# Two mixture-of-experts stages: the down projection in split fp32r products, and routing weights applied by VectorE

## What was changed

The down projection of both stages becomes three fp32r products. Its weights are split in advance into high and low parts, as the others are: ScalarE rounds, GpSimd subtracts. The hidden rows of each block are split as well: VectorE writes them in fp32 (two buffers), ScalarE rounds them to fp32r and GpSimd subtracts that to get the low part (four buffers). The down projection follows three blocks behind instead of two. In stage two VectorE multiplies by the routing weights, reading them from their PSUM bank, so that ScalarE's copy and GpSimd's multiplication are gone; the next spread waits for that multiplication. Some buffers of the two stages share their space, and the second stage's down weights are loaded one step earlier. The core of the diff:

```diff
-    LAG = 2
+    LAG = 3
+    RAW = 2
...
-        parts = sb("parts", [P, 2, 2, blocks, P], F32R, during)
+        parts = sb("parts", [P, 3, 2, blocks, P], F32R, during)
...
-        hid = sb("hid", [P, LAG + 1, W], F32, late)
+        hid = sb("hid", [P, RAW, W], F32, late)
+        hparts = sb("hparts", [P, LAG + 1, 2, W], F32R, late)
...
-        def weigh_hidden(c, i):
-
-            n, m = blocks * c + i, (blocks - shared) * c + i
-            pool.wait_ge(scaled_ready, m + 1)
-            pool.wait_ge(bc_copied, m + 1)
-            after(pool, hid_used, n - LAG)
-            nc.gpsimd.tensor_tensor(hid[:, n % (LAG + 1), :], scaled[:, m % 2, :], bcS[:, m % 2, :],
-                                    ALU.mult).then_inc(hid_weighed, 1)
+        def hidden_low(n):
+
+            pool.wait_ge(hid_high, n + 1)
+            nc.gpsimd.tensor_tensor(hparts[:, n % (LAG + 1), 1, :], hid[:, n % RAW, :],
+                                    hparts[:, n % (LAG + 1), 0, :].bitcast(F32), ALU.subtract).then_inc(hid_low, 1)
...
             for i in range(blocks):
+                if c or i:
+                    hidden_low(blocks * c + i - 1)
                 if more and i == TURN:
                     input_low(c + 1)
-                if not unscaled(i):
-                    weigh_hidden(c, i)
...
                 if piece_ahead(c, i):
+                    if piece_ahead(c, i) == 1:
+                        weight_low(0, range(2, 3))
                     weight_low(piece_ahead(c, i))
...
+        def weigh(c, i):
+
+            n, m = blocks * c + i, (blocks - shared) * c + i
+            dve.wait_ge(bc_full, m + 1)
+            dve.wait_ge(scaled_ready, m + 1)
+            after(dve, hid_low, n - RAW + 1)
+            nc.vector.tensor_tensor(hid[:, n % RAW, :], scaled[:, m % 2, :], bc[:], ALU.mult).then_inc(hid_ready, 1)
+
         def hidden(c, i):
             n = blocks * c + i
+            if i and not unscaled(i - 1):
+                weigh(c, i - 1)
...
-        def weight_high(k):
+        def weight_high(k, kinds=range(3)):
...
-        def weights_copied(c, i):
-            m = FILLS * c + i
-            act.wait_ge(bc_full, m + 1)
-            after(act, hid_weighed, m - 1)
-            nc.scalar.copy(bcS[:, m % 2, :], bc[:]).then_inc(bc_copied, 1)
+        def hidden_high(n):
+            act.wait_ge(hid_ready, n + 1)
+            after(act, hid_used, n - LAG)
+            nc.scalar.copy(hparts[:, n % (LAG + 1), 0, :], hid[:, n % RAW, :]).then_inc(hid_high, 1)
...
                 tanhs(c, i)
+                if c or i:
+                    hidden_high(blocks * c + i - 1)
...
-                after(pe, bc_copied, FILLS * c + f)
+                if FILLS * c + f:
+                    pe.wait_ge(hid_ready, hidden_count(FILLS * c + f - 1))
...
         def down(c, i):
             n = blocks * c + i
-            pe.wait_ge(*hidden_written(n))
+            pe.wait_ge(hid_low, n + 1)
             if i == 0:
                 after(pe, outT_read, c)
-                if c == 0:
-                    pe.wait_ge(weights[2], 16)
-            nc.tensor.matmul(acc[:], Wd[:, i, :], hid[:, n % (LAG + 1), :], start=(i == 0),
-                             stop=(i == blocks - 1)).then_inc(hid_used, 1)
+            if c == 0:
+                pe.wait_ge(w_low, 3 * (i // PIECE) + 3)
+            product(acc[:], 2, i, hparts[:, n % (LAG + 1)], hid_used, i == 0, i == blocks - 1)
...
-                if not unscaled(i):
-                    spread(c, i)
                 if i >= LAG:
                     down(c, i - LAG)
                 elif c:
                     down(c - 1, blocks - LAG + i)
+                if not unscaled(i):
+                    spread(c, i)
```

More of the change, by code:

```diff
@@ L1273, in attention, with experts @@
     return programs, run
-def experts(nc, ctx, X, ident, bank, d, tag, E, blocks, shared, n_scaled, weights_early, ahead, ahead_at, out_dram=None,
-            stored=None):
+def experts(nc, ctx, X, ident, bank, d, tag, E, blocks, shared, n_scaled, weights_early, ahead, ahead_at, kept,
+            out_dram=None, stored=None):
     def sb(name, shape, dt=F32, during=ctx):
@@ L1299, in experts @@
     pairs = E // 2
-    LAG = 2
+    LAG = 3
+    RAW = 2
     PAD = 6
-    Wr = sb("Wr", [P, E])
-    Wg = sb("Wg", [P, blocks, P])
-    Wu = sb("Wu", [P, blocks, P])
+    Wr = Wg = Wu = sel = half = stats = mv = veps = rstd = xn = xnT = xparts = sel_in = None
+    lg = top = match = rep = chosen = diff = th = w2 = ez = cw = split = combT = None
     Wd = parts = None
@@ L1310, in place_weights @@
         Wd = sb("Wd", [P, blocks, P], F32, during)
-        parts = sb("parts", [P, 2, 2, blocks, P], F32R, during)
[L1313 to L1333, removed]
+        parts = sb("parts", [P, 3, 2, blocks, P], F32R, during)
+    def place_router():
+        nonlocal Wr, Wg, Wu, sel, half, stats, mv, veps, rstd, xn, xnT, xparts, sel_in
+        nonlocal lg, top, match, rep, chosen, diff, th, w2, ez, cw, split, combT
+        Wr = sb("Wr", [P, E])
+        if not kept:
+            kept.update(Wg=sb("Wg", [P, blocks, P]), Wu=sb("Wu", [P, blocks, P]), xn=sb("xn", [P, T, D]),
+                        xnT=sb("xnT", [P, 2, W]), xparts=sb("xparts", [P, 2, 2, W], F32R))
+        Wg, Wu = kept["Wg"][:, 0:blocks, :], kept["Wu"][:, 0:blocks, :]
+        xn, xnT, xparts = kept["xn"], kept["xnT"], kept["xparts"]
+        sel = sb("sel", [2 * E, pairs, 2 if n_scaled else 1, P], F32R)
+        half = sb("half", [P, T])
+        stats = sb("stats", [P, T, 6])
+        mv = sb("mv", [P, T, 2])
+        veps = sb("veps", [P, T])
+        rstd = sb("rstd", [P, T])
+        sel_in = xnT[0:2 * E].rearrange("p c w -> p (c w)")
+        lg = sb("lg", [P, T, E + PAD])
+        top = sb("top", [P, T, 8])
+        match = sb("match", [P, T, 8])
+        rep = sb("rep", [P, T, E + PAD])
+        chosen = sb("chosen", [P, T, E])
+        diff = sb("diff", [P, T])
+        th = sb("th", [P, T])
+        w2 = sb("w2", [P, T])
+        ez = sb("ez", [P, T, E])
+        cw = sb("cw", [P, T, E])
+        split = sb("split", [P, T, 2 * E], F32R)
+        combT = sb("combT", [2 * E, 2, W], F32R)
@@ L1335, in experts @@
     misc, route, gate_bank, up_bank, bc, acc = bank[0], bank[1], bank[2:4], bank[4:6], bank[6], bank[7]
-    xs = xsparts = bcS = tanh = gated = scaled = hid = outT = None
+    xs = xsparts = tanh = gated = scaled = hid = hparts = outT = None
     def place_rest(late):
-        nonlocal xs, xsparts, bcS, tanh, gated, scaled, hid, outT
+        nonlocal xs, xsparts, tanh, gated, scaled, hid, hparts, outT
         if not weights_early:
@@ L1346, in place_rest @@
         else:
-            bcS = sb("bcS", [P, 2, W], F32, late)
             scaled = sb("scaled", [P, 2, W], F32, late)
@@ L1361, in experts @@
     w_high, w_low, x_high, x_low = sem("w_high"), sem("w_low"), sem("x_high"), sem("x_low")
-    xs_high, xs_low, bc_copied = sem("xs_high", n_scaled), sem("xs_low", n_scaled), sem("bc_copied", not n_scaled)
+    xs_high, xs_low = sem("xs_high", n_scaled), sem("xs_low", n_scaled)
     chain, split_ready = sem("chain"), sem("split_ready")
@@ L1368, in experts @@
     scaled_ready, hid_ready, hid_used = sem("scaled_ready", not n_scaled), sem("hid_ready"), sem("hid_used")
-    hid_weighed = sem("hid_weighed", not n_scaled)
+    hid_high, hid_low = sem("hid_high"), sem("hid_low")
     outT_read, out_full, x_new = sem("outT_read"), sem("out_full"), sem("x_new")
@@ L1393, in hidden_done, with hidden_count @@
             return scaled_ready, (blocks - shared) * c + i + 1
[L1394 to L1401, removed]
+        return hid_ready, n + 1
+    def hidden_count(m):
+        c, i = m // (blocks - shared), m % (blocks - shared)
+        return blocks * c + i + 1
     def X_chunk(c, t=0, n=T):
@@ L1416, in sync_program @@
         sp.dma_start(Wu[:], d[tag + "Wu"]).then_inc(weights[1], 16)
-        yield
+        if not weights_early:
+            yield
         sp.dma_start(Wd[:], d[tag + "Wd"]).then_inc(weights[2], 16)
+        if weights_early:
+            yield
         if ahead_at["tensor"]:
@@ L1437, in inverse_deviation, with weight_low @@
             nc.gpsimd.tensor_tensor(rstd[:], veps[:], half[:], ALU.pow).then_inc(rstd_ready, 1)
-        def weight_low(k):
+        def weight_low(k, kinds=range(3)):
             piece = slice(PIECE * k, PIECE * k + PIECE)
-            for i, w in enumerate((Wg, Wu)):
-                pool.wait_ge(w_high, 2 * k + i + 1)
+            for i in kinds:
+                w = (Wg, Wu, Wd)[i]
+                pool.wait_ge(w_high, 3 * k + i + 1)
                 nc.gpsimd.tensor_tensor(parts[:, i, 1, piece, :], w[:, piece, :],
@@ L1474, in gpsimd_program @@
         if not weights_early:
-            weight_low(0)
+            weight_low(0, range(2))
         if n_scaled:
@@ L1493, in gpsimd_program @@
                     next(ahead["gpsimd"])
+        hidden_low(blocks * CHUNKS - 1)
     def vector_program(dve):
@@ L1595, in hidden @@
```

(45 more changed lines are left out.)

## The computation

```python
# stage one: 8 experts, hidden 192
h = einsum('nc,ech->neh', xf, W1)
g = einsum('nc,ech->neh', xf, W3)
y = einsum('neh,ehc->nec', silu(h) * g, W2)
out = einsum('nec,ne->nc', y, comb)             # comb: top-2 softmax weights
# stage two: 16 experts, hidden 64, and a shared expert
g = einsum('th,ehm->etm', x, w_gate)
u = einsum('th,ehm->etm', x, w_up)
eo = einsum('etm,emh->eth', silu(g) * u, w_down)
out = einsum('te,eth->th', route, eo) + silu(x @ ws_gate) * (x @ ws_up) @ ws_down
```

## The kernel as it stood

| | before |
|---|---|
| time, median of 3 runs | 724.86 us (717.65 to 726.96) |
| the profiled execution, span | 724.7 us |
| TensorE busy | 649.0 us, 90% |
| VectorE busy | 512.5 us, 71% |
| ScalarE busy | 385.1 us, 53% |
| GpSimd busy | 240.3 us, 33% |
| fp32 down projection, 168 records | 94.5 us |
| three-product matmuls of the gate and the up (stage two and stage one's gate), 360 records | 126.9 us |
| stage one's blocks, first to last | about 253 to 405 us |
| stage two's blocks | about 606 to 720 us |

### Profiler output for the unedited kernel

The page is one execution under the profiler, slowest core; times in us unless marked ns, Lnnn a source line. Parts: engine busy times, 40 slices in busy tenths (PEclk is TensorE's granted clock), DMA queues, the critical chain, the costliest instruction groups (busy, mean ns, idle before and its releaser), DMA issues. The chain is left out here.

```text
span 724.7 us, 11805 instructions
## 1 busy us (share of the span) xinstructions
PE 649.0 (90%) x3584; PEld 410.7 (57%) x3584; DVE 512.5 (71%) x1474; ACT 385.1 (53%) x788; POOL 240.3 (33%) x193
## 2 busy tenths in 40 slices
PE   2879878878879798999999799999999988999997
PEld 2456556556657454545455466666666555565654
DVE  6286786786787678787876577767777664567753
ACT  1556666566566433434335367767677642444442
POOL 5044453453447454323233400000000301444432
PEclk9789999999999879999999999999999985899999
DMA  9889988978998200000000111011310101000000
GB/s 278 258 270 299 324 238 257 291 225 255 283 300 250 85 12 0 2 0 1 0 1 1 37 37 38 13 26 37 111 30 1 30 1 33 1 7 9 15 7 22
DMA packets 88930, 74.05 MB, mean 102 GB/s; under 512 B 4979, under 2 KB 85366, under 8 KB 88870
## 3 DMA queue, kind: packets, MB, share of 16 engines
q1 hardware_dynamic: 88150, 72.71, 33.9%
q0 software_dynamic: 144, 0.52, 0.3%
q10 hardware_dynamic: 576, 0.07, 0.1%
HBM read 34.50 MB, written 30.41 MB: 90 GB/s over the span
## 5 line engine op out<-in xcount | busy, mean ns | idle before, releaser
L1779 PE MATMUL bank<-m_s_xparts,m_s_parts 128*128 128x512 f32 x360 | 126.9, 479 | 1.2 <-PEq L1269 0.9
L259 POOL TENSOR_TENSOR a_Tm<-a_T,a_rowmax 128x512 f32<-128x512 f32 x64 | 95.8, 1497 | 95.4 <-DVE a_rowmax L327 86.6
L1591 DVE SCALAR_TENSOR_TENSOR m_s_gated<-m_s_tanh,bank 128x512 f32<-128x512 f32 x84 | 57.5, 685 | 63.0 <-ACT m_s_tanh L1678 62.9
L876 DVE TENSOR_REDUCE a_nmax<-bank 128x2 f32<-128x512 f32 x128 | 87.7, 696 | 19.1 <-PE bank L1101 17.9
L997 ACT ACTIVATE a_PT<-bank 128x512 f32<-128x512 f32 x128 | 73.5, 611 | 51.6 <-PE bank L1118 51.6
L1678 ACT ACTIVATE m_s_tanh<-bank 128x512 f32<-128x512 f32 x84 | 50.1, 597 | 88.1 <-PE bank L1779 86.7
L1814 PE MATMUL bank<-m_s_hid,m_s_Wd 128*128 128x512 f32 x168 | 94.5, 648 | 0.0
L1779 PEld LDWEIGHTS bank<-m_s_xparts,m_s_parts 128*128 128x128 f32 x360 | 69.2, 199 | 37.7 <-issue 26.8
L327 DVE CUSTOM_DVE_ANT_0 a_T<-bank,a_tr 128x128 f32<-128x128 f32 (+1 forms) x256 | 75.4, 351 | 17.7 <-PE bank L571 16.9
L443 ACT COPY a_qe<-bank 128x512 f32<-128x512 f32 x96 | 54.6, 592 | 36.7 <-PE bank L560 32.2
L1464 POOL TENSOR_TENSOR m_s_hid<-m_s_scaled,m_s_bcS 128x512 f32<-128x512 f32 x32 | 40.8, 1279 | 84.2 <-DVE m_s_scaled L1602 52.5
(11 more groups left out here) (161 smaller groups left out, 1152.7 us busy)
## 6 DMA issues: line engine op xcount, KB each, us to landing
relative_scores<-a_qe SPq DMA_DIRECT2D x32, 512.0 KB, 4.9
a_tr<-relative_scores SPq DMA_DIRECT2D x32, 512.0 KB, 6.4
relative_scores<-a_qe SPq DMA_DIRECT2D x32, 256.0 KB, 4.9
a_tr<-relative_scores SPq DMA_DIRECT2D x32, 256.0 KB, 4.6
a_kmask<-a_kst SPq DMA_DIRECT2D x64, 128.0 KB, 3.9
relative_scores<-a_mask SPq DMA_DIRECT2D x8, 512.0 KB, 7.0
a_ctxT<-in_ctxT_dram SPq DMA_DIRECT2D x16, 128.0 KB, 4.0
out_dram<-X SPq DMA_DIRECT2D x4, 256.0 KB, 2.3
```

Of the source, the lines that this page charges most:

```text
L259: nc.gpsimd.tensor_tensor(Tm[:, g % 2, :, c], T[:, g % 2, :, c], rowmax[:, g % 2, t, :].unsqueeze(2).to_broadcast([P, HH, P * (t + 1)]), A ...
L876: nc.vector.tensor_reduce(nmax[:, g % 2, f // 2, c:c + QUAD + 1:QUAD], score_bank(u, f)[:].rearrange("p (h j) -> p h j", j=S), AX.X, ALU.m ...
L1591: nc.vector.scalar_tensor_tensor(gated[:, n % 2, :], tanh[:, n % 2, :], 1.0, gate_bank[n % 2][:], ALU.add, ALU.mult).then_inc(gated_ready, 1)
L1779: ins = nc.tensor.matmul(to, parts[:, which, wp, i, :], x[:, xp, :], start=(n == 0), stop=(n == 2))
```

## On the chip

Run time went up by 6.3%.

| | before | changed |
|---|---|---|
| time, median | 725.91 us (4 runs) | 769.41 us (4 runs, 765.74 to 775.38) |
| ratio to before | | 1.0629, 95% interval 1.0556 to 1.0702 |
| the profiled execution, span | 724.7 us | 763.8 us |
| TensorE busy | 649.0 us | 650.1 us, 85% |
| VectorE busy | 512.5 us | 542.4 us, 71% |

A forecast was written before the change was run, and what follows sets the result against it. The prediction took TensorE to set the pace in both expert stages. It summed 8 us from stage one plus 7 from stage two minus 4 at the stage ends to 11 us saved, giving 714 us, range 701 to 728.

The forecast's parts named there:

- 4 for the ends of the stages: End of each stage: the last block passes ScalarE and GpSimd before its down projection, about 2 us more each, 4 lost.
- the credit of 8 us for stage one: Stage one: 2 us gained in each middle chunk, 4 in the last, nothing in the first; 8 us.
- the credit of 7 for stage two: Stage two: middle chunks gain 0.5 us each, first and last 3 each, with VectorE at 25.6 us; 7 us.
- The strongest way to the other side: GpSimd at nearly 90% holds up VectorE's small routing operations, starving TensorE; about 738 us; chance of slower 0.11.

## Looking back

### Why the prediction was wrong

The forecast was 714 us, with 701 to 728 as its range; it came out 769, slower by 6.3%. The forecast credited stage one with 8 us and stage two with 7, and took off 4 for the ends of the stages. In the profiled executions, 39.1 us apart, stage one's chunks became 21.3 us longer, stage two's 11.7, the stretch between them 5.7 and the end of the kernel 1.8.

Two steps failed, the credit of 8 us for stage one and the credit of 7 for stage two, and both in one way: they compared sums of work of each engine, where the change builds new waits into programs that run in order. Taking GpSimd's subtraction of the hidden rows away, with TensorE's products kept, brought 769.4 us to 744.9; taking ScalarE's rounding away too, to 740.6; and letting ScalarE copy the spread weights out of their single PSUM bank again, so that the next spread no longer waits for VectorE, to 722.4, 0.6% below the kernel before. In order of size, by medians: 24.5 us by GpSimd's subtraction with the buffers that wait for it (19.1 between the two profiled executions), 18.2 by the bank (18.0), and 4.2 by the rounding, which is not clear of the noise. The steps were taken in this order alone: the changed kernel with only the bank copied was not run, nor was the subtraction told apart from its buffers. The runs that show this leave the low part of the hidden rows out, so they show causes and do not compute what the changed kernel does.

- *"Three fp32r products save 0.36 us of the down projection, 30 us over 84 blocks."* The mechanism is right, the size was half of it: 0.17 us a block. In stage two an undisturbed block went from 2.87 to 2.70 us, and a middle chunk, freed of the waits, from 27.4 to 26.1 with VectorE weighing from the copy and to 25.7 with GpSimd weighing. The 1.06 us taken for the fp32 projection was read right behind a spread, and some 0.2 us follow a spread whatever comes next; the three last projections of the kernel before, with no spread ahead, took 2.59 us, 0.86 each, against 0.69 now. In stage one even the 0.17 did not arrive. There twelve blocks would give 2.0 us a chunk, but with no splitting of the hidden rows at all and the weighing back on GpSimd the second chunk took 36.7 us, against 36.8 in the kernel before (first row, that kernel; second row, that run):

```profile
292.80:329.60 36.80, 36.28 (x129) 18.94 (x128) 28.96 (x70) 13.44 (x25) 12.41 (x10) 1.00 0.00 1
```

```profile
291.60:328.30 36.70, 35.07 (x141) 21.12 (x141) 29.05 (x70) 13.62 (x25) 12.54 (x10) 1.00 0.00 1
```

  TensorE was busy 1.2 us less and waited 1.1 us more, 1.6 against 0.5: for VectorE's routing, for scaled inputs and for ScalarE's copy of the sum. The last two waits come up with the down projection three blocks behind in the kernel before as well, where a middle chunk took 37.6 us. So in stage one waits for other engines took the place of what TensorE saved.

- *"In stage two VectorE gets 25.6 us of work in a chunk, TensorE needs 23.8, so the middle chunks gain 0.5 us, the first and last 3 each."* This step failed. The work was forecast well: VectorE had 24.7 us. But the chunk took 34.0, since engines' work was compared as sums, and the new order of events was left out. With the multiplication reading PSUM directly, the one bank for spread weights comes free only when VectorE has weighed; VectorE does so behind statistics, normalization and routing; and TensorE, which takes its program in order, stands at the next spread meanwhile with products ready behind it. Moving the weighing ahead of that work within VectorE's program changed nothing (771.1 us), since the next block's then came late. Copying the bank to SBUF on ScalarE gave 26.1 us a chunk with 23.6 us of VectorE work in it, against 33.5 us and 24.2 without the copy: 4.7 us of TensorE's waits for the weighing went, and its busy time fell by 2.9 us with the clock back at 1.00. The first chunk gained nothing (31.4 us in both kernels), and the last 1.5 us of the 3.

- *"GpSimd gets 28 us of work in 32 and holds up VectorE's small operations; the middle chunks of stage one still gain 2 us each, the last 4."* This step failed too, and it cost the most. GpSimd's work was right (27.4 us), the direction wrong: the middle chunks went from 36.8 to 40.8 and the last from 36.2 to 42.3. Without the subtraction the middle ones took 36.1. The mechanism that the forecast named, GpSimd holding up VectorE, is a part of it. Four normalizations of VectorE, 1.11 us when GpSimd is idle, took 2.06 at this place in the kernel before, beside one subtraction of GpSimd, and 3.03 in the changed kernel beside two, one right behind the other (first line, the kernel before; the others, the changed kernel):

```profile
297.91 2.06 DVE L1521 TENSOR_SCALAR m_s_xn<-X,m_s_mv,m_s_rstd 128x128 f32<-128x128 f32 x4 [1.12 <-POOL m_s_rstd L1437]
```

```profile
304.04 1.27 POOL L1465 TENSOR_TENSOR m_s_xsparts<-m_s_xs,m_s_xsparts 128x512 fp32r<-128x512 f32 x1
304.10 3.03 DVE L1531 TENSOR_SCALAR m_s_xn<-X,m_s_mv,m_s_rstd 128x128 f32<-128x128 f32 x4 [1.12 <-POOL m_s_rstd L1446]
305.26 1.28 POOL L1471 TENSOR_TENSOR m_s_hparts<-m_s_hid,m_s_hparts 128x512 fp32r<-128x512 f32 x1
```

  The Trainium skill, GPSIMD Engine Reference, Specifications, says that GpSimd shares its SBUF interfaces with VectorE and contends with VectorE instructions in a two-port mode or with two SBUF inputs. The trace agrees, with 3.03 and 2.06 against 1.11 us, though it does not show which of the two cases holds. All of it added 1.0 us to VectorE's busy time in a chunk (29.96 against 28.96), and TensorE waited 1.4 us for these normalizations, which it did not in the run without the subtraction. The rest came through queues: GpSimd worked off two blocks' subtractions in a row, VectorE waited 1.53 us there for one of only two buffers of hidden rows, the scaled input came late, and TensorE waited 1.74 us for it (2.2 us in the chunk for scaled inputs, 0.7 without the subtraction). The clock added to it: behind that wait TensorE was granted 0.65 for 4 us, and its busy time in the chunk was 36.71 us against 35.02. So of the 4.7 us between the two chunks 2.9 are waits and 1.7 busy time. That the queue of the two buffers causes the waits for scaled inputs is read from the timeline; no run gave the kernel more buffers.

- *"In the first chunk GpSimd gets about 36 us of work, so nothing is gained."* Its work was 34.9 us, but the chunk went from 40.7 to 48.0; without the subtraction it took 45.2, without the rounding as well 41.0. The last step took ScalarE's rounding away and with it the limit of two buffers, to which the forecast gave no price.

- *"At each stage's end the last block passes ScalarE and GpSimd first, about 2 us more."* Right for the kernel's end: from the last tanh to the end 9.9 us against 8.1. At the end of stage one it was worse: from the last tanh of stage one to the first of stage two 210.1 us against 204.4. The copy of the last sum came 9.1 us behind that tanh, against 4.6; TensorE waited 3.5 us there for GpSimd's subtractions, the first of them behind a 3.55 us memset for the next attention in GpSimd's program. That is not all of it, for without the subtraction the stretch still took 209.1 us and without the rounding 206.6 (runs that differ in stage two alone gave 206.7 and 207.9); what holds the rest is open.

- *"The strongest way to the other side is GpSimd at nearly 90%, at about 738 us."* It pointed at the right engine in stage one, with too small a price: GpSimd's subtraction, with the buffers that wait for it, cost 24.5 us. It did not see the bank.

- Not in the forecast at all: TensorE's clock. The granted clock was 1.00 through the middle chunks before, and 0.96 in those of stage one and 0.90 in those of stage two after. Windows of the changed kernel in stage two's second chunk: the first holds a wait of TensorE for the weighing (2.40 us, up to 670.43), the others follow it:

```profile
666.00:670.00 4.00, 2.03 (x9) 1.31 (x7) 2.81 (x15) 0.60 (x1) 1.48 (x2) 1.00 0.00 0
670.00:675.00 5.00, 4.57 (x10) 3.10 (x10) 3.63 (x6) 1.72 (x3) 2.29 (x2) 0.51 0.02 3
675.00:680.00 5.00, 5.00 (x21) 3.40 (x20) 1.76 (x3) 2.80 (x5) 1.83 (x3) 0.80 0.00 0
680.00:686.00 6.00, 5.83 (x29) 4.21 (x28) 4.43 (x14) 1.83 (x4) 2.24 (x2) 1.00 0.10 27
```

  TensorE was busy 2.03 of 4 us, and in the next 5 us it was granted 0.51, the lower level of 1.2 GHz instead of 2.4. In the chain of waits nine products behind that wait took 4.14 us, against 2.27 in an undisturbed block. The Trainium skill, TensorE: Matmul & The Clock Gate, What's actually happening, says that the throttled state is the default and activity releases it; the trace agrees, with the 0.51 after the wait and the rise later while TensorE was busy. So the wait of 2.4 us cost TensorE 1.87 us more in the next nine products alone. In the run with the bank copied the clock was 1.00 throughout stage two's middle chunks.

### What to carry to other kernels

Before a copy between two engines is dropped, ask what the copy sets free: here ScalarE's 0.59 us copy released the only bank for spread weights early, and without it TensorE's order hung on VectorE's backlog. An engine's total work in a stage says whether a change can fit, not whether it does; follow the new semaphores through the in-order programs, with the number of buffers at each, above all where rarer work (normalization, routing) stands in the same queue. And when a short operation is priced from a chain, read it in two neighbourhoods, since the cost of what went ahead can sit in its row.

### What was not expected of the hardware

Some 0.2 us of TensorE's time go with a small spread matmul (32 partitions, 512 columns), beyond its own 0.42 in the chain: the nine products behind it took 2.27 us, and 2.07 without it. Why is open; no run separated it. Three fp32r products of 128x128 by 128x512 took 0.69 us, one fp32 matmul of that size 0.86, so splitting an fp32 operand is worth 0.17 us of TensorE here, far less than the 1.28 us of GpSimd and 0.61 of ScalarE that the split of each block's hidden rows takes. These lie on other engines, and are only free where those have slack and buffers.
